# Attention scores from whole fp32 keys and queries instead of high and low fp32r parts

## The chip, the cores and the metric

The kernel runs as one program on the 8 NeuronCores of one Trainium2 chip. Each core has TensorE (PE: matrix products and transposes, into PSUM banks), ScalarE (ACT), VectorE (DVE), GpSimd (POOL) and a queue that starts transfers (SP). The metric is the device time in microseconds of the slowest core. The kernel before took 82.69 us, the median of 3 runs (82.26 to 83.11).

## The reference

`x` is (4, 1024, 128). The block is feed-forward, attention, feed-forward, each added to `x`:

```
x = x + 0.5 * ffn(layernorm(x))
x = x + attn(layernorm(x))
x = x + 0.5 * ffn(layernorm(x))

ffn(x):  h = s0 * (concat[x, -x] @ sign(k0)); h = 2*relu(h)
         h = s1 * (h @ sign(k1));             h = 2*relu(h)
         return s2 * (h @ sign(k2))
attn(x): q, k, v = x @ Wq.T + bq, x @ Wk.T + bk, x @ Wv.T + bv
         qk = q @ k.T
         theta = 0.5 + 0.2*sigmoid(qk) + 0.15*tanh(qk) + 0.1*relu(qk)
         return (softmax(theta) @ v) @ Wo.T + bo
```

The widths are 128, 512, 512, 128 in the feed-forward part and 128 in attention, with one head. `relu(qk)` stands in the exponent, so the scores are wanted nearly in full fp32.

## The kernel before

Core 2b + h has the queries of half h of batch entry b: 512 tokens, and it computes the first feed-forward part for all 1024 tokens of its entry, since it needs the keys of both halves. Tokens are in groups of 256 (g = 0 to 3; 4 and 5 are the two groups of its own half in the last feed-forward part), in tiles of 128 (j = 0 to 3 of each half h).

**Split products.** Each feed-forward activation is kept as two fp32r parts: ACT copies the PSUM bank into the high part, DVE subtracts it from the bank to get the low part, and PE multiplies both with the exact weights. The keys (L387 on ACT, L666 on DVE), the queries (L392, L673) and the folded query weights (L353, L573) are split in the same way. Of the product of two split factors three of the four parts are taken, `split_product` at L956: high by high, high by low, low by high, each one fp32r matmul. A tile of scores is 128 queries by 512 keys. There are 8 of them, (h, j), so 24 matmuls with 512 columns, and 6 with 256 columns for the two groups of queries.

**Attention.** Queries and keys are folded into one 128x128 matrix, so that the keys are the normalised tokens themselves, transposed on PE (L951) and copied out by ACT with 1 added. For each score tile DVE takes relu and the row's maximum (L680), ACT takes tanh of half the score (L399) and tanh of the score (L406), DVE adds them (L691, L697), PE transposes the sum (L980), ACT takes the exponential (L413), and PE multiplies it with the normalised tokens and a column of ones (L990). The operands of L990 are plain fp32.

**What sets the order.** Everything is written out by hand: one list of calls for each engine, and semaphores between them. No engine takes a step before the one ahead of it in its own list. The lists around the change:

```
PE:  ... queries(0) transpose_wo queries(1) transpose_ffn(3) fold_value scores(0,0) scores(0,1)
     scores(0,3) scores(0,2) transpose_keys(2) transpose_keys(3) fold_bias scores(1,1)
     transpose_theta(0,0) scores(1,0) scores(1,3) attend(0,0) transpose_theta(0,1) scores(1,2)
     transpose_theta(1,1) attend(0,1) ...
ACT: ... queries_high(0) wo_out queries_high(1) tanh_half(0,0) keys_high(2) tanh_full(0,1)
     keys_high(3) tanh_full(0,0) tanh_half(0,1) exps(0,0) out_bias_row ...
```

Keys 2 and 3 (the other half's tokens) are transposed only after the four score tiles of the first half, and ACT copies each out between two steps of the tanh work.

Of the kernel before, what the change touches and what calls it, by code (L numbers as in the profile page):

```python
# [9 lines left out]
ACT = mybir.ActivationFunctionType  # L10
F32 = mybir.dt.float32
F32R = mybir.dt.float32r
U8 = mybir.dt.uint8

P = 128
EPS = 1e-5
K_SIGMOID, K_TANH, K_RELU = 0.2, 0.15, 0.1
HI, LO = 0, 1
# [18 lines left out]
W_QUERY_BANK = 7  # L37
# [10 lines left out]
KEY_BANK = {0: 3, 1: 4, 2: 6, 3: 0}  # L48
QUERY_BANK = {0: 7, 1: 1}
S_BANK = {(0, 0): 7, (0, 1): 2, (0, 2): 4, (0, 3): 1, (1, 0): 7, (1, 1): 0, (1, 2): 7, (1, 3): 6}  # L50
# [20 lines left out]
FFN_OUT = [0, 1, 2, 3, 4]  # L71
KEY_HI = [0, 1, 2, 3]
QUERY_HI = [0, 1]
# [15 lines left out]
NORMALISE = [0, 1, 2, 3]  # L89
KEY_LO = [1, 0, 2, 3]  # L90
QUERY_LO = [0, 1]
RELU_MAX = [(0, 0), (0, 1), (1, 1), (0, 2), (0, 3), (1, 0), (1, 2), (1, 3)]
# [11 lines left out]
def macaron_kernel(nc, x, w, b, bo, k0, k1, k2, s, out):  # L104
    CHUNKS, CH, D = x.shape
# [6 lines left out]
    PAIR = 2 * P  # L112
# [14 lines left out]
    with ExitStack() as ctx:  # L127
        def sb(name, shape, dt=F32):
            return ctx.enter_context(nc.sbuf_tensor(name, shape, dt))

        def sem(name):
            return ctx.enter_context(nc.semaphore(name))

        def signal(name, order=(0,)):
            return Signal(sem(name), order)
# [19 lines left out]
        wo_t = sb("wo_t", [P, D])  # L155
        w_query = sb("w_query", [P, 2, D], F32R)
        w_val = sb("w_val", [P, D])
        out_bias = sb("out_bias", [P, D])
        ones = sb("ones", [P, P])
# [23 lines left out]

        key_t = sb("key_t", [P, 2, 2, CH], F32R)
        query_t = sb("query_t", [P, 2, CH], F32R)
        terms = sb("terms", [P, 2, NJ, CH])
# [11 lines left out]
        bank = [ctx.enter_context(nc.psum_tensor(f"bank_{i}", [P, CH], F32)) for i in range(8)]  # L198
# [12 lines left out]
        key_ps, query_ps, s_ps = signal("key_ps", TRANSPOSE_KEYS), signal("query_ps", QUERIES), signal("s_ps", SCORES)  # L211
# [3 lines left out]
        w1_rest = signal("w1_rest", W1_REST)  # L215
        wo_done, w_query_hi, out_bias_done = signal("wo_done"), signal("w_query_hi"), signal("out_bias_done")
        x_hi, h1_hi, h2_hi = signal("x_hi", X_HI), signal("h1_hi", H1_HI), signal("h2_hi", H2_HI)
        ffn_done, key_hi, query_hi = signal("ffn_done", FFN_OUT), signal("key_hi", KEY_HI), signal("query_hi", QUERY_HI)
        tanh_h_done, tanh_f_done = signal("tanh_h_done", TANH_HALF), signal("tanh_f_done", TANH_FULL)
# [6 lines left out]
        mag_step, scale_done, wb_step, wb_done = sem("mag_step"), signal("scale_done"), sem("wb_step"), signal("wb_done")  # L226
        w_query_done, w_val_done = signal("w_query_done"), signal("w_val_done")
        x_lo, h1_lo, h2_lo = signal("x_lo", X_LO), signal("h1_lo", H1_LO), signal("h2_lo", H2_LO)
        bn_done, ffn_stats_done = signal("bn_done", FFN_BN), signal("ffn_stats_done", FFN_STATISTICS)
        bn_1_done, stats_done = signal("bn_1_done", BN), signal("stats_done", STATISTICS)  # L230
        res_done, xn_ready, neg_mean_done = signal("res_done", RESIDUAL), signal("xn_ready", NORMALISE), signal("neg_mean_done", NORMALISE_ACT)
        key_done, query_done = signal("key_done", KEY_LO), signal("query_done", QUERY_LO)
        relu_done, shifted, theta_done = signal("relu_done", RELU_MAX), signal("shifted", SHIFT_ADD), signal("theta_done", ADD_TANH_FULL)
# [103 lines left out]
        def _(act):  # L337
# [12 lines left out]

            def w_query_high():
                act.wait_ge(*w_query_ps[0])
                nc.scalar.activation(w_query[:, HI, :], bank[W_QUERY_BANK][:, 0:D], ACT.Copy).then_inc(w_query_hi.sem, 1)  # L353

# [18 lines left out]
            def ffn_out(g):  # L373
                act.wait_ge(*y_ps[g])
                nc.scalar.activation(ffn_t[:, slot(g), :], bank[Y_BANK[g]][:, 0:PAIR], ACT.Copy).then_inc(ffn_done.sem, 1)
# [8 lines left out]
            def keys_high(g):  # L384
                cols = slice(g % 2 * PAIR, (g % 2 + 1) * PAIR)
                act.wait_ge(*key_ps[g])
                nc.scalar.activation(key_t[:, g // 2, HI, cols], bank[KEY_BANK[g]][:, 0:PAIR], ACT.Identity,  # L387
                                     bias=ones[:, 0:1]).then_inc(key_hi.sem, 1)

            def queries_high(g):  # L390
                act.wait_ge(*query_ps[g])
                nc.scalar.activation(query_t[:, HI, g * PAIR:(g + 1) * PAIR], bank[QUERY_BANK[g]][:, 0:PAIR],  # L392
                                     ACT.Copy).then_inc(query_hi.sem, 1)

# [60 lines left out]
            ffn_out(2)  # L455
            w_query_high()
            ffn_out(3)
# [55 lines left out]
        def _(dve):  # L513
# [56 lines left out]

            def w_query_low():
                dve.wait_ge(*w_query_hi[0])
                nc.vector.tensor_tensor(w_query[:, LO, :], bank[W_QUERY_BANK][:, 0:D], w_query[:, HI, :].bitcast(F32),  # L573
                                        ALU.subtract).then_inc(w_query_done.sem, 1)

            def w_val_sum():
                dve.wait_ge(*w_val_ps[0])
                nc.vector.scalar_tensor_tensor(w_val[:], bo_wide[:], 1.0 / D, bank[W_VAL_BANK][:, 0:D],
                                               ALU.mult, ALU.add).then_inc(w_val_done.sem, 1)
# [30 lines left out]
            def hidden_2(g, p):  # L610
                dve.wait_ge(*h2_hi[g, p])
                low, z = hidden_ap(g, p, h2, LO, Z2_BANK)
                high, _ = hidden_ap(g, p, h2, HI, Z2_BANK)
                nc.vector.scalar_tensor_tensor(low, z, 0.0, high.bitcast(F32), ALU.max, ALU.subtract).then_inc(h2_lo.sem, 1)  # L614
# [28 lines left out]
            def statistics(g):  # L643
                dve.wait_ge(*bn_1_done[g])
                dve.sem_inc(dve_gate, 1)
                for j in tiles(g):
                    last = nc.vector.bn_aggr(mean_var[:, j, :], stats[:, j, :])
                last.then_inc(stats_done.sem, 1)
# [8 lines left out]
            def negative_mean(g):  # L657
# [3 lines left out]
                                               ALU.mult, ALU.mult).then_inc(neg_mean_done.sem, 1)  # L661

            def keys_low(g):
                cols = slice(g % 2 * PAIR, (g % 2 + 1) * PAIR)
                dve.wait_ge(*key_hi[g])
                nc.vector.scalar_tensor_tensor(key_t[:, g // 2, LO, cols], bank[KEY_BANK[g]][:, 0:PAIR], 1.0,  # L666
                                               key_t[:, g // 2, HI, cols].bitcast(F32),
                                               ALU.add, ALU.subtract).then_inc(key_done.sem, 1)

            def queries_low(g):  # L670
                cols = slice(g * PAIR, (g + 1) * PAIR)
                dve.wait_ge(*query_hi[g])
                nc.vector.tensor_tensor(query_t[:, LO, cols], bank[QUERY_BANK[g]][:, 0:PAIR],  # L673
                                        query_t[:, HI, cols].bitcast(F32), ALU.subtract).then_inc(query_done.sem, 1)

# [88 lines left out]
            hidden_2(3, 0)  # L764
            keys_low(1)
            keys_low(0)
            w_query_low()
            residual(2)
            moments(2)
            statistics(2)  # L770
            queries_low(0)
            residual(3)
            queries_low(1)
            moments(3)
# [6 lines left out]
            shift_add(0, 0)  # L781
            keys_low(2)
            keys_low(3)
            add_tanh_full(0, 0)
# [55 lines left out]
        def _(pe):  # L840
            def take(free):

                if free:
                    pe.wait_ge(*free)
# [108 lines left out]

            def split_product(out_ap, lhs, rhs):
                for n, (a, b) in enumerate(((HI, HI), (HI, LO), (LO, HI))):
                    last = nc.tensor.matmul(out_ap, lhs(a), rhs(b), start=(n == 0), stop=(n == 2))  # L956
                return last

            def queries(g, free=None):
                cols = slice(g * PAIR, (g + 1) * PAIR)  # L960
                take(free)
                pe.wait_ge(*key_done[g])
                pe.wait_ge(*w_query_done[0])
                split_product(bank[QUERY_BANK[g]][:, 0:PAIR], lambda a: w_query[:, a, :],
                              lambda b: key_t[:, 0, b, cols]).then_inc(query_ps.sem, 1)

            def scores(h, j, free=None):
                take(free)
                pe.wait_ge(*query_done[j // 2])
                pe.wait_ge(*key_done[2 * h])  # L970
                pe.wait_ge(*key_done[2 * h + 1])
                split_product(bank[S_BANK[h, j]][:], lambda a: query_t[:, a, j * P:(j + 1) * P],
                              lambda b: key_t[:, h, b, :]).then_inc(s_ps.sem, 1)

# [183 lines left out]
```

## Time and profile before

| | us |
|---|---|
| median of 3 runs (lowest, highest) | 82.69 (82.26, 83.11) |
| the profiled execution, its whole time | 83.14 |
| its span, first to last instruction of the slowest core (core 3) | 81.0 |
| span of the fastest core (core 6) | 77.6 |
| busy on core 3: PE, DVE, ACT, POOL | 70.5, 55.5, 37.6, 14.5 |
| share of the chain of waits: PE, DVE, ACT, issue | 71%, 16%, 4%, 4% |

The profile is one execution. Its whole time is 2.1 us more than the span, for what lies before the first and behind the last instruction. The kernel has three stages: the first feed-forward part to about 35 us, attention to about 63 us, the last feed-forward part to 81 us. Engines in rows: PE is the matmul, PEld the weight load ahead of it. A row of a group gives start, length, engine, line, operation, output and inputs, shape and count; lengths of overlapping instructions are merged, so that the step from one instruction to the next is read from the starts of rows. "PEclk" is the TensorE clock granted, 1.00 for 2.4 GHz and 0.50 for 1.2 GHz.

### The profile page before, as it was taken

To read this page: it belongs to the slowest core of one execution; us is meant where nothing else is said; L and a number is where in the kernel's file an instruction comes from. 1 tells how busy PE (TensorE), PEld (TensorE's weight loads), DVE (VectorE), ACT (ScalarE), POOL (GpSimd) and SP (SyncE) were. 2 spreads that over 40 slices of the span, in tenths; PEclk is the share of its full clock that TensorE was granted. 3 is DMA by queue.
4 is the path that set the end of the run, shared out by engine and by line. 5 is a ranking of instruction groups with operands and counts; after the bars stand their busy time and mean duration, and the time that the engine had idled before them with its cause. 6 is when DMAs were issued, how large, how long until landed. Compare 5 with 4: busy or idle time off the path is not lost.

```text
span 81.0 us, 1515 instructions; the slowest of 8 cores (77.6 to 81.0 us)
## 1 busy us (share of the span) xinstructions
PE 70.5 (87%) x504; PEld 65.4 (81%) x504; DVE 55.5 (69%) x165; ACT 37.6 (46%) x83; POOL 14.5 (18%) x38
## 2 busy tenths in 40 slices
PE   5995999999999999999939704999999999999960
PEld 5952999999999999996637603999898898899760
DVE  1057357978928169989999995993989672771560
ACT  1421516778160126852394729708866333722400
POOL 4005001985200044004400600000000400050000
PEclk9999999999999999999999999659999999999999
DMA  0887300000000000000000000000000000000011
GB/s 17 233 142 192 65 0 0 0 8 4 0 0 0 0 0 0 8 0 0 0 0 0 0 0 4 0 8 0 0 0 0 4 0 8 0 0 0 0 65 65
DMA packets 2873, 1.67 MB, mean 21 GB/s; under 512 B 818, under 2 KB 2738, under 8 KB 2866
## 3 DMA queue, kind: packets, MB, share of 16 engines
q1 hardware_dynamic: 2592, 1.44, 7.5%
q10 hardware_dynamic: 274, 0.13, 0.5%
q8 instruction: 4, 0.07, 0.3%
q14 instruction: 3, 0.02, 0.1%
HBM read 1.31 MB, written 0.26 MB: 19 GB/s over the span
## 4 chain that ended last, share of the span: by engine, by line
PE 71%; DVE 16%; ACT 4%; issue 4%; ACTq 0%; DVEq 0%
PE bank L911 30%; PE bank L898 9%; PE bank L990 7%; PE bank L923 5%; PE bank L956 5%; PE bank L1006 4%; PE bank L980 3%; DVE terms L680 3%; DVE terms L697 2%; ACT tanh_f L406 2%; DVE terms L691 2%; DVE max_step L686 2%; PE bank L944 1%; PE bank L933 1%; PE bank L866 1%
## 5 line engine op out<-in xcount | busy, mean ns | idle before, releaser
L911 PE MATMUL bank<-h,w 128*128 128x256 f32 x192 | 26.4, 290 | 0.1
L911 PEld LDWEIGHTS bank<-h,w 128*128 128x128 f32 x192 | 24.5, 194 | 0.3 <-DVE h L608 0.3
L371 ACT ACTIVATE h<-bank 128x512 fp32r<-128x512 f32 x12 | 7.2, 598 | 11.1 <-PE bank L911 11.1
L614 DVE SCALAR_TENSOR_TENSOR h<-bank,h 128x512 fp32r<-128x512 f32 x12 | 8.1, 683 | 5.7 <-ACT h L371 5.6
L898 PE MATMUL bank<-x_t,w 128*128 128x256 f32 x48 | 8.8, 335 | 1.0 <-DVE w L540 0.9
L990 PE MATMUL bank<-xn_ones,p_t 128*128 128x130 f32 x64 | 9.5, 300 | 0.1
L608 DVE SCALAR_TENSOR_TENSOR h<-bank,h 128x512 fp32r<-128x512 f32 x12 | 8.1, 681 | 2.1 <-ACT h L366 2.0
L990 PEld LDWEIGHTS bank<-xn_ones,p_t 128*128 128x128 f32 x64 | 9.0, 215 | 0.5 <-ACT p_t L413 0.3
L366 ACT ACTIVATE h<-bank 128x512 fp32r<-128x512 f32 x12 | 6.8, 598 | 4.8 <-PE bank L898 4.8
L898 PEld LDWEIGHTS bank<-x_t,w 128*128 128x128 f32 x48 | 7.7, 235 | 1.6 <-DVE w L540 1.4
L980 PE MATMUL bank<-ident,terms 128*128 128x128 f32 x32 | 5.4, 305 | 3.3 <-ACT tanh_f L406 3.3
L956 PE MATMUL bank<-key_t,query_t 128*128 128x512 f32 x24 | 6.5, 406 | 1.3 <-DVE key_t L666 0.9
L980 PEld LDWEIGHTS bank<-ident,terms 128*128 128x128 f32 x32 | 4.1, 154 | 3.8 <-ACT tanh_f L406 3.5
L413 ACT ACTIVATE p_t<-bank 128x512 f32<-128x512 f32 x8 | 4.8, 604 | 4.9 <-PE bank L980 4.9
L285 POOL TENSOR_TENSOR token_scale<-ffn_mean_var,eps_mhalf 128x2 f32<-128x2 f32 x6 | 1.2, 200 | 31.4 <-DVE ffn_mean_var L601 31.4
L923 PE MATMUL bank<-h,w 128*128 128x256 f32 x40 | 6.8, 291 | 0.0
L399 ACT ACTIVATE tanh_h<-bank 128x512 f32<-128x512 f32 x8 | 4.8, 604 | 3.3 <-DVE terms L680 3.3
L956 PEld LDWEIGHTS bank<-key_t,query_t 128*128 128x128 f32 x24 | 4.2, 188 | 2.6 <-DVE key_t L666 1.0
L691 DVE SCALAR_TENSOR_TENSOR terms<-terms,row_max,tanh_h 128x512 f32<-128x512 f32 x8 | 5.9, 744 | 0.3 <-ACT tanh_h L399 0.3
L697 DVE SCALAR_TENSOR_TENSOR terms<-tanh_f,terms 128x512 f32<-128x512 f32 x8 | 5.4, 686 | 0.9 <-ACT tanh_f L406 0.7
L361 ACT ACTIVATE x_t<-bank 128x256 fp32r<-128x256 f32 x6 | 2.3, 384 | 7.5 <-PE bank L866 7.4
L923 PEld LDWEIGHTS bank<-h,w 128*128 128x128 f32 x40 | 5.4, 189 | 0.1
(93 smaller groups left out, 95.8 us busy)
## 6 DMA issues: line engine op xcount, KB each, us to landing
x_sb<-x_dram SPq DMA_DIRECT2D x2, 128.0 KB, 2.5
k_u<-k_dram SPq DMA_DIRECT2D x1, 256.0 KB, 4.6
x_sb<-x_dram SPq DMA_DIRECT2D x1, 256.0 KB, 5.6
w_raw<-w_dram SPq DMA_DIRECT2D x1, 256.0 KB, 5.1
out_dram<-x_sb SPq DMA_DIRECT2D x2, 128.0 KB, 1.9
k_u<-k_dram ACTq DMA_DIRECT2D x1, 128.0 KB, 3.0
bo_wide<-bo_dram SPq DMA_DIRECT2D x1, 64.0 KB, 6.2
k_u<-k_dram SPq DMA_DIRECT2D x1, 64.0 KB, 5.9
```

Of the source, the lines that this page charges most:

```text
L366: nc.scalar.activation(out_ap, z, ACT.Relu).then_inc(h1_hi.sem, 1)
L371: nc.scalar.activation(out_ap, z, ACT.Relu).then_inc(h2_hi.sem, 1)
L608: nc.vector.scalar_tensor_tensor(low, z, 0.0, high.bitcast(F32), ALU.max, ALU.subtract).then_inc(h1_lo.sem, 1)
L614: nc.vector.scalar_tensor_tensor(low, z, 0.0, high.bitcast(F32), ALU.max, ALU.subtract).then_inc(h2_lo.sem, 1)
L691: nc.vector.scalar_tensor_tensor(terms[:, h, j, :], terms[:, h, j, :], row_max[:, h, j:j + 1], tanh_h[:, j, :], ALU.subtract, ALU.add).the ...
L697: nc.vector.scalar_tensor_tensor(terms[:, h, j, :], tanh_f[:, j, :], K_TANH / (K_SIGMOID / 2), terms[:, h, j, :], ALU.mult, ALU.add).then_ ...
L898: last = nc.tensor.matmul(bank[Z1_BANK[g, p]][:, i * PAIR:(i + 1) * PAIR], weights, x_t[:, slot(g), part, :], start=(part == HI), stop=(pa ...
L911: last = nc.tensor.matmul(bank[Z2_BANK[g, p]][:, i * PAIR:(i + 1) * PAIR], w1[:, t, cols], h1[:, slot(g), part, t, :], start=(i == 0 and t ...
L923: last = nc.tensor.matmul(bank[Y_BANK[g]][:, 0:PAIR], w2[:, t, :], h2[:, slot(g), part, t, :], start=(t == 0 and part == HI), stop=(t == T ...
L956: last = nc.tensor.matmul(out_ap, lhs(a), rhs(b), start=(n == 0), stop=(n == 2))
L980: last = nc.tensor.transpose(bank[THETA_BANK[h, j]][:, cols], terms[:, h, j, cols], ident[:])
L990: last = nc.tensor.matmul(bank[ATT_BANK[h, j]][:, 0:VW], p_t[:, n % 4, t * P:(t + 1) * P], xn_ones[:, h * NJ + t, :], start=(t == 0), stop ...
```

## The change

Keys, queries and the folded query weights are kept whole, as plain fp32, in one copy that ACT makes. The seven DVE steps that made low parts are gone (`keys_low` four times, `queries_low` twice, `w_query_low`), with their places in DVE's list. Who waited for a low part now waits for ACT's copy. `split_product` is gone: each group of queries and each tile of scores is one fp32 matmul in the program, where three fp32r matmuls stood. The lists of PE, ACT and POOL keep their order.

```diff
-        w_query = sb("w_query", [P, 2, D], F32R)
+        w_query = sb("w_query", [P, D])
...
-        key_t = sb("key_t", [P, 2, 2, CH], F32R)
-        query_t = sb("query_t", [P, 2, CH], F32R)
+        key_t = sb("key_t", [P, 2, CH])
+        query_t = sb("query_t", [P, CH])
...
-        key_done, query_done = signal("key_done", KEY_LO), signal("query_done", QUERY_LO)
...
+        ffn_done, key_done, query_done = signal("ffn_done", FFN_OUT), signal("key_done", KEY_HI), signal("query_done", QUERY_HI)
...
             def keys_high(g):
                 cols = slice(g % 2 * PAIR, (g % 2 + 1) * PAIR)
                 act.wait_ge(*key_ps[g])
-                nc.scalar.activation(key_t[:, g // 2, HI, cols], bank[KEY_BANK[g]][:, 0:PAIR], ACT.Identity,
-                                     bias=ones[:, 0:1]).then_inc(key_hi.sem, 1)
+                nc.scalar.activation(key_t[:, g // 2, cols], bank[KEY_BANK[g]][:, 0:PAIR], ACT.Identity,
+                                     bias=ones[:, 0:1]).then_inc(key_done.sem, 1)
 
             def queries_high(g):
                 act.wait_ge(*query_ps[g])
-                nc.scalar.activation(query_t[:, HI, g * PAIR:(g + 1) * PAIR], bank[QUERY_BANK[g]][:, 0:PAIR],
-                                     ACT.Copy).then_inc(query_hi.sem, 1)
+                nc.scalar.activation(query_t[:, g * PAIR:(g + 1) * PAIR], bank[QUERY_BANK[g]][:, 0:PAIR],
+                                     ACT.Copy).then_inc(query_done.sem, 1)
...
-            def w_query_low():
-                dve.wait_ge(*w_query_hi[0])
-                nc.vector.tensor_tensor(w_query[:, LO, :], bank[W_QUERY_BANK][:, 0:D], w_query[:, HI, :].bitcast(F32),
-                                        ALU.subtract).then_inc(w_query_done.sem, 1)
...
-            def keys_low(g):
-                cols = slice(g % 2 * PAIR, (g % 2 + 1) * PAIR)
-                dve.wait_ge(*key_hi[g])
-                nc.vector.scalar_tensor_tensor(key_t[:, g // 2, LO, cols], bank[KEY_BANK[g]][:, 0:PAIR], 1.0,
-                                               key_t[:, g // 2, HI, cols].bitcast(F32),
-                                               ALU.add, ALU.subtract).then_inc(key_done.sem, 1)
-
-            def queries_low(g):
-                cols = slice(g * PAIR, (g + 1) * PAIR)
-                dve.wait_ge(*query_hi[g])
-                nc.vector.tensor_tensor(query_t[:, LO, cols], bank[QUERY_BANK[g]][:, 0:PAIR],
-                                        query_t[:, HI, cols].bitcast(F32), ALU.subtract).then_inc(query_done.sem, 1)
...
             hidden_2(2, 1)
             hidden_2(3, 0)
-            keys_low(1)
-            keys_low(0)
-            w_query_low()
             residual(2)
             moments(2)
             statistics(2)
-            queries_low(0)
             residual(3)
-            queries_low(1)
             moments(3)
...
             w_val_sum()
             shift_add(0, 0)
-            keys_low(2)
-            keys_low(3)
             add_tanh_full(0, 0)
...
-            def split_product(out_ap, lhs, rhs):
-                for n, (a, b) in enumerate(((HI, HI), (HI, LO), (LO, HI))):
-                    last = nc.tensor.matmul(out_ap, lhs(a), rhs(b), start=(n == 0), stop=(n == 2))
-                return last
-
             def queries(g, free=None):
                 cols = slice(g * PAIR, (g + 1) * PAIR)
                 take(free)
                 pe.wait_ge(*key_done[g])
                 pe.wait_ge(*w_query_done[0])
-                split_product(bank[QUERY_BANK[g]][:, 0:PAIR], lambda a: w_query[:, a, :],
-                              lambda b: key_t[:, 0, b, cols]).then_inc(query_ps.sem, 1)
+                nc.tensor.matmul(bank[QUERY_BANK[g]][:, 0:PAIR], w_query[:], key_t[:, 0, cols], start=True,
+                                 stop=True).then_inc(query_ps.sem, 1)
 
             def scores(h, j, free=None):
                 take(free)
                 pe.wait_ge(*query_done[j // 2])
                 pe.wait_ge(*key_done[2 * h])
                 pe.wait_ge(*key_done[2 * h + 1])
-                split_product(bank[S_BANK[h, j]][:], lambda a: query_t[:, a, j * P:(j + 1) * P],
-                              lambda b: key_t[:, h, b, :]).then_inc(s_ps.sem, 1)
+                nc.tensor.matmul(bank[S_BANK[h, j]][:], query_t[:, j * P:(j + 1) * P], key_t[:, h, :], start=True,
+                                 stop=True).then_inc(s_ps.sem, 1)
```

DVE's list from the first two score tiles (L680 before, L659 now) to the second `shift_add` (L691 before, L670 now; L697 and L676 are `add_tanh_full`), before:

```order
L680 TENSOR_SCALAR terms,row_max<-bank 128x512 x2
L653 TENSOR_SCALAR xn_ones<-x_sb,mean_var,rstd 128x128 x2
L578 SCALAR_TENSOR_TENSOR w_val<-bo_wide,bank 128x128
L691 SCALAR_TENSOR_TENSOR terms<-terms,row_max,tanh_h 128x512
L666 SCALAR_TENSOR_TENSOR key_t<-bank,key_t 128x256 x2
L697 SCALAR_TENSOR_TENSOR terms<-tanh_f,terms 128x512
L691 SCALAR_TENSOR_TENSOR terms<-terms,row_max,tanh_h 128x512
```

and now:

```order
L659 TENSOR_SCALAR terms,row_max<-bank 128x512 x2
L645 TENSOR_SCALAR xn_ones<-x_sb,mean_var,rstd 128x128 x2
L570 SCALAR_TENSOR_TENSOR w_val<-bo_wide,bank 128x128
L670 SCALAR_TENSOR_TENSOR terms<-terms,row_max,tanh_h 128x512
L676 SCALAR_TENSOR_TENSOR terms<-tanh_f,terms 128x512
L670 SCALAR_TENSOR_TENSOR terms<-terms,row_max,tanh_h 128x512
```

The two low key parts between `shift_add` and `add_tanh_full` are gone; nothing else moved. ACT's list of the changed kernel, from the first two key copies (L384) over the queries (L389) to the tanh steps (L396 of half the score, L403 of the score):

```order
L384 ACTIVATE key_t<-bank,ones 128x256 x2
L372 ACTIVATE ffn_t<-bank 128x256
L350 ACTIVATE w_query<-bank 128x128
L372 ACTIVATE ffn_t<-bank 128x256
L389 ACTIVATE query_t<-bank 128x256
L346 ACTIVATE wo_t<-bank 128x128
L389 ACTIVATE query_t<-bank 128x256
L396 ACTIVATE tanh_h<-bank 128x512
L384 ACTIVATE key_t<-bank,ones 128x256
L403 ACTIVATE tanh_f<-bank 128x512
L384 ACTIVATE key_t<-bank,ones 128x256
L403 ACTIVATE tanh_f<-bank 128x512
```

It is the list of before with other line numbers: the copy of keys 2 still stands between the first two tanh steps, the copy of keys 3 ahead of the third.

## Rows read from the trace of the kernel before

**Rows 1.** Spans of cores, with the mean granted TensorE clock.
```profile
core 3: 81.0 us, clock 0.979
...
core 6: 77.6 us, clock 0.975
```

**Rows 2.** Chain of waits of core 3, 35 to 51 us: start, length, what.
```profile
35.17 0.62 DVE x_sb L620 x2
...
36.74 0.38 DVE query_t L673
...
37.22 2.99 PE bank L956 x12
...
42.31 0.52 DVE terms L697
...
50.29 0.96 PE bank L956 x3
```

**Rows 3.** Timeline of PE, core 3.
```profile
35.37 0.52 PE L956 MATMUL bank<-key_t,w_query 128*128 128x256 f32 x3
35.73 0.27 PE L872 MATMUL bank<-ident,w_raw 128*128 128x128 f32 x1
...
36.62 0.46 PE L884 MATMUL bank<-wo_t,w_bias 128*128 128x128 f32 x2
37.22 2.99 PE L956 MATMUL bank<-key_t,query_t 128*128 128x512 f32 x12
40.04 0.38 PE L951 MATMUL bank<-ident,xn_ones 128*128 128x128 f32 x2
...
49.31 0.66 PE L980 MATMUL bank<-ident,terms 128*128 128x128 f32 x4 [3.26 <-ACT tanh_f L406]
50.29 0.96 PE L956 MATMUL bank<-key_t,query_t 128*128 128x512 f32 x3 [0.32 <-ACT tanh_h L399]
51.09 0.84 PE L980 MATMUL bank<-ident,terms 128*128 128x128 f32 x4
51.73 1.94 PE L990 MATMUL bank<-xn_ones,p_t 128*128 128x130 f32 x8
53.46 1.06 PE L980 MATMUL bank<-ident,terms 128*128 128x128 f32 x4
54.31 2.16 PE L990 MATMUL bank<-xn_ones,p_t 128*128 128x130 f32 x16
```

**Rows 4.** Timeline of PE, core 3, from 54.96 us: twelve and the next group.
```profile
54.96 1.51 PE L990 MATMUL bank<-xn_ones,p_t 128*128 128x130 f32 x12
56.30 0.93 PE L980 MATMUL bank<-ident,terms 128*128 128x128 f32 x7
```

**Rows 5.** Groups of DVE by line, 33 to 43 us: busy us, mean ns.
```profile
L666 DVE SCALAR_TENSOR_TENSOR key_t<-bank,key_t 128x256 fp32r<-128x256 f32 x4 | 1.5, 415 | 0.1
...
L673 DVE TENSOR_TENSOR query_t<-bank,query_t 128x256 fp32r<-128x256 f32 x2 | 0.8, 399 | 0.0
...
L573 DVE TENSOR_TENSOR w_query<-bank,w_query 128x128 fp32r<-128x128 f32 x1 | 0.3, 282 | 0.0
```

**Rows 6.** Timeline of ACT, core 3.
```profile
40.46 0.48 ACT L387 ACTIVATE key_t<-bank,ones 128x256 fp32r<-128x256 f32 x1 [0.23 <-PE bank L951]
...
41.69 0.59 ACT L406 ACTIVATE tanh_f<-bank 128x512 f32<-128x512 f32 x1
```

**Rows 7.** Timeline of DVE, core 3.
```profile
40.84 0.74 DVE L691 SCALAR_TENSOR_TENSOR terms<-terms,row_max,tanh_h 128x512 f32<-128x512 f32 x1
```

**Rows 8.** Windows of core 3: PE, PEld, DVE, ACT, POOL busy, PEclk.
```profile
47.89:51.30 3.41, 1.67 (x9) 1.25 (x10) 2.40 (x6) 2.64 (x7) 0.00 (x0) 1.00 0.01 2
51.30:54.71 3.41, 3.41 (x18) 3.41 (x17) 3.41 (x7) 0.92 (x4) 0.00 (x0) 0.50 0.02 5
```

**Rows 9.** Windows of core 5, the same columns.
```profile
46.20:49.64 3.44, 2.92 (x10) 2.26 (x11) 2.66 (x5) 2.67 (x7) 0.00 (x0) 0.50 0.01 2
49.64:53.05 3.41, 3.41 (x18) 3.41 (x17) 2.59 (x6) 0.83 (x2) 0.00 (x0) 0.50 0.02 5
```

More of the change, by code:

```diff
@@ L89 @@
 NORMALISE = [0, 1, 2, 3]
-KEY_LO = [1, 0, 2, 3]
-QUERY_LO = [0, 1]
 RELU_MAX = [(0, 0), (0, 1), (1, 1), (0, 2), (0, 3), (1, 0), (1, 2), (1, 3)]
@@ L215, in macaron_kernel @@
         w1_rest = signal("w1_rest", W1_REST)
-        wo_done, w_query_hi, out_bias_done = signal("wo_done"), signal("w_query_hi"), signal("out_bias_done")
+        wo_done, w_query_done, out_bias_done = signal("wo_done"), signal("w_query_done"), signal("out_bias_done")
         x_hi, h1_hi, h2_hi = signal("x_hi", X_HI), signal("h1_hi", H1_HI), signal("h2_hi", H2_HI)
-        ffn_done, key_hi, query_hi = signal("ffn_done", FFN_OUT), signal("key_hi", KEY_HI), signal("query_hi", QUERY_HI)
+        ffn_done, key_done, query_done = signal("ffn_done", FFN_OUT), signal("key_done", KEY_HI), signal("query_done", QUERY_HI)
         tanh_h_done, tanh_f_done = signal("tanh_h_done", TANH_HALF), signal("tanh_f_done", TANH_FULL)
@@ L226, in macaron_kernel @@
         mag_step, scale_done, wb_step, wb_done = sem("mag_step"), signal("scale_done"), sem("wb_step"), signal("wb_done")
-        w_query_done, w_val_done = signal("w_query_done"), signal("w_val_done")
+        w_val_done = signal("w_val_done")
         x_lo, h1_lo, h2_lo = signal("x_lo", X_LO), signal("h1_lo", H1_LO), signal("h2_lo", H2_LO)
@@ L349, in wo_out, with w_query_out @@
                 nc.scalar.activation(wo_t[:], bank[WO_BANK][:, 0:D], ACT.Copy).then_inc(wo_done.sem, 1)
-            def w_query_high():
+            def w_query_out():
                 act.wait_ge(*w_query_ps[0])
-                nc.scalar.activation(w_query[:, HI, :], bank[W_QUERY_BANK][:, 0:D], ACT.Copy).then_inc(w_query_hi.sem, 1)
+                nc.scalar.activation(w_query[:], bank[W_QUERY_BANK][:, 0:D], ACT.Copy).then_inc(w_query_done.sem, 1)
             def out_bias_row():
@@ L455, in _ @@
             ffn_out(2)
-            w_query_high()
+            w_query_out()
             ffn_out(3)
```

## The prediction, written before the changed kernel ran

> **What bounds the kernel now.** I read the spans of the cores first. Core 3 needs 81.0 us, core 6 77.6 [rows 1]; the metric is the slowest, so everything below is core 3. Second the shares of the chain of waits on the page: PE 71%, DVE 16%, ACT 4%. A change that takes work from DVE and may give some to PE must therefore be followed along the chain, stretch by stretch. Third the chain itself where the change works [rows 2]. From 35.17 us it goes DVE residual, DVE statistics, the low part of the first queries at 36.74, and only then PE with twelve score passes from 37.22. Behind them it passes through the transposes of keys 2, ACT's key copies and tanh steps, to DVE's `add_tanh_full` at 42.31, and stays with DVE and ACT until 50.29, where PE takes over with the last score tile but one in the way of everything (scores(1,2)) and holds the chain until about 58.7. So three of the 24 score passes are on the chain near 50 us, twelve near 37, and the other nine are beside DVE work.
>
> **What a whole fp32 product costs.** The trace has no fp32 matmul with 512 columns. It has L990, whole fp32 with 130 columns: the program has four to a tile and the trace eight, so one whole product is two passes. At full clock twelve passes start between 54.96 and 56.30 [rows 4]: 1.34 / 12 = 0.112 us each. Is that the columns or the weight load, which is always 128 wide? At half clock eight passes take 53.46 - 51.73 = 1.73, 0.216 each, and the four one-pass transposes of 128 columns 54.31 - 53.46 = 0.85, 0.213 each [rows 3]. The ratio 1.02 is that of 130 to 128 columns, which the weight load would not show. I take the columns to be the limit and scale: 0.112 x 512 / 130 = 0.440 a pass, **0.88 us a whole score product**. The twelve fp32r passes take 40.04 - 37.22 = 2.82; less 0.08 for a slower first one, 0.229 each, so three are **0.69 us**. The upper end is a first pass with 0.11 more, as the three from 50.29 show (51.09 - 50.29 = 0.80 against 0.69). The lower end is a whole pass no dearer than an fp32r pass of the same width: 2 x 0.229 = 0.46, if the 0.112 of L990 was the weight load after all. I take 0.88, because the half-clock rows speak for columns, and keep 0.46 for the range.
>
> The Trainium skill says the same in another count (FP8 and Floating Point Precision, TensorE Precision Notes): true fp32 is four passes through the array, high and low of either side. Counted as four passes of the fp32r price, 4 x 0.229, a product would be 0.92 instead of 0.88, and the sum below 0.84 us instead of 0.67. It speaks against this change: three of the four parts were what the kernel computed before.
>
> **Part 1, queries and the start of the scores.** A group of queries was three passes, 35.73 - 35.37 = 0.36 [rows 3], and becomes two of 0.112 x 256 / 130 = 0.22, 0.44 together: 0.08 later. ACT copies the queries, then Wo, and `fold_value` on PE waits for Wo: 36.62 becomes 36.70. It is itself a whole fp32 product, two passes, about 0.3 until the array is free: 37.00. Here the scores used to wait for the low part of the queries, 36.74 + 0.38 on DVE, until 37.22 [rows 2]. That wait is gone, since ACT's copy of the queries lands near 36.4. Gain: **-0.22 us**. The low keys 0 and 1 and the low query weights, 2 x 0.415 + 0.28 of DVE time [rows 5], gain nothing: the residual step behind them waits for transposes of PE until 35.17, which move by nothing. Nor does anything ahead of 35 us change.
>
> **Part 2, the four score tiles of the first half.** Four whole products from 37.00 end at 37.00 + 4 x 0.88 = 40.52. The transposes of keys 2 stand behind them in PE's list and started at 40.04: **+0.48 us net** of part 1. ACT's copy of keys 2 waited for them, 0.23 idle [rows 6], and the two tanh steps and the copy of keys 3 run back to back behind it, so `tanh_full(0,0)` moves from 41.69 to 42.17 and ends at 42.76.
>
> **Part 3, DVE's relief.** The low parts of keys 2 and 3 stood on DVE between 41.50 (behind `shift_add` at 40.84 [rows 7]) and 42.31. Taking them away looks like 0.8 us. But `add_tanh_full(0,0)`, next in the list, needs ACT's `tanh_full(0,0)`, which ended at 41.69 + 0.59 = 42.28 [rows 6]: it started 0.03 behind that. DVE is merely idle there from now on, and by part 2 for longer, until 42.8. All seven DVE steps together, 4 x 0.415 + 2 x 0.40 + 0.28 = 2.7 us busy [rows 5], leave only the 0.22 of part 1. What is late next is ACT, behind PE. scores(1,1) used to wait for the low part of keys 3 near 42.3; it now waits for ACT's copy, 0.48 late but without DVE's 0.4 behind it, so it starts when it did.
>
> **Part 4, 42.8 to 50.8.** DVE and ACT pass the chain between them and every step moves by 0.48. PE's tiles scores(1,1), (1,0), (1,3) are 0.2 dearer each, and are wanted by DVE about a microsecond or more behind their end: nothing. PE's idle stretch of 3.26 us ahead of 49.31 [rows 3] covers them; without it they would cost 0.6.
>
> **Part 5, scores(1,2).** It starts at 50.77 and is on the chain, with nothing beside it. 0.80 becomes 0.11 + 0.88 = 0.99: **+0.19 us**. From there PE is the chain and the list has no more changed products; the shift stays to the end.
>
> **Sum:** -0.22 + 0.70 + 0.19 = +0.67 us (0.70 being 0.48 + 0.22); with 0.08 for a slower first pass in part 2, 0.75. I take 0.7. The profiled execution stands at 83.14, 0.45 over the median of 82.69. The forecast against the median is 82.69 + 0.7 = **83.4 us**, against the profiled execution's own time 83.8.
>
> **Rivals.**
> *Cheap passes.* A whole product is 0.46. Then keys 2 are transposed by 38.9, but keys 3 wait for DVE to normalise them (after 40), so the ACT chain gains only about 0.3, and scores(1,2) 0.11 + 0.46 against 0.80, 0.23. 82.69 - 0.5 = 82.2. For it: the transposes, with one pass and 128 columns, take nearly the same as a pass of L990. Against it: the half-clock ratio above.
> *The clock is spared.* Behind PE's idle stretch the clock is at half from 51.30 to 54.71 [rows 8], while PE is the chain; 3.41 us at half cost about 1.7. PE does more between 43 and 46 now, and the idle stretch shrinks by 0.4. If that keeps the clock at 2.4 GHz: 82.69 + 0.7 - 1.7 = 81.7, faster than before. It decides if PE's granted clock stays 1.00 right through 46 to 55 us. Against it: cores 3 and 5 both show such a stretch behind the idle one [rows 8, 9], and in core 3 the next products now begin 0.48 later and nearer to 51.30.
> *Half clock twice.* Core 5 has two such stretches in a row, 46.20 to 53.05 [rows 9]. With scores(1,2) later the slowest core may get the second as well, +1.7: 82.69 + 0.7 + 1.7 = 85.1. Against it: in core 3 PE is busy without a gap from 51.30 on.
>
> **Chances.** Forecast 0.68 (its own range 83.0 to 84.0, from 0.92 or 0.85 a product and runs of a kernel that differ by 0.85 us); cheap passes 0.10; clock spared 0.12; half clock twice 0.10. The range 81.8 to 84.2 holds nearly all of the forecast, the cheap passes and part of the spared clock, and leaves the double stretch out: 0.8. A measurement of this kernel tells about 1%, 0.83 us, from no change: 81.9 to 83.5 is "the same". The forecast lies just inside, so it gives 0.28 of its 0.68 to slower. Slower: 0.28 + 0.10 = 0.38. Same: 0.38 + 0.09 + 0.03 = 0.50. Faster: 0.09 + 0.03 = 0.12.
>
> **What would show it.** Two passes in the trace for each score product, 0.44 us from start to start. The first score pass 0.2 us earlier after `fold_value` with no wait for DVE. ACT's copy of keys 2 idle longer before it, and DVE idle ahead of `add_tanh_full(0,0)` for over a microsecond. The later score tiles without a waiter; scores(1,2) to the transposes behind it 1.0 us. A pass near 0.23, or a granted clock that stays full past 46 us, would prove me wrong, and so would DVE still busy right up to `add_tanh_full(0,0)`.

## The result, and the profile after

The changed kernel took 83.47 us (median of 11 runs) against 83.00 us for the kernel before (11 runs, these beside them). The ratio is **1.0065, 95% interval 1.0038 to 1.0093**: 0.54 us slower (0.32 to 0.77). The forecast was 0.7 slower, 83.4. Medians are of all executions; the ratios, here and below, leave out those in which one half of the chip ran at a lower clock than the other or that took over 1.5% longer than the fastest, which leaves ten of these eleven, three of the six of e5, three of the five of e6 and two of the six of e7.

The profiled execution took 83.41 us, its slowest core, core 6, 81.2. First the page of this profile, busy time of the engines (before: PE 70.5, PEld 65.4, DVE 55.5):

```profile
PE 71.5 (88%) x494; PEld 63.2 (78%) x494; DVE 53.4 (66%) x158; ACT 37.6 (46%) x83; POOL 14.5 (18%) x38
```

PE has ten instructions less (20 passes for 30) and is busy 1.0 us longer; DVE has seven instructions and 2.1 us less. Core 6 reaches the queries 0.19 us earlier than core 3 did in the profile of before (35.18 against 35.37). That is not the change: on cores that run the first layer at full speed the queries start at 32.75 in the profile of before (core 6) and at 32.74 in this one (core 4). The last section shows how such cores differ from the slow ones. So I count from the first query product. The timeline of PE, core 6, answers to [rows 3]:

```profile
35.18 0.59 PE L931 MATMUL bank<-key_t,w_query 128*128 128x256 f32 x2
35.62 0.27 PE L844 MATMUL bank<-ident,w_raw 128*128 128x128 f32 x1
...
36.51 0.46 PE L856 MATMUL bank<-wo_t,w_bias 128*128 128x128 f32 x2
36.81 3.61 PE L939 MATMUL bank<-key_t,query_t 128*128 128x512 f32 x8
40.25 0.61 PE L923 MATMUL bank<-ident,xn_ones 128*128 128x128 f32 x4
...
42.14 1.10 PE L939 MATMUL bank<-key_t,query_t 128*128 128x512 f32 x2 [1.04 <-ACT key_t L384]
...
49.50 0.66 PE L947 MATMUL bank<-ident,terms 128*128 128x128 f32 x4 [2.91 <-ACT tanh_f L403]
50.48 1.70 PE L939 MATMUL bank<-key_t,query_t 128*128 128x512 f32 x2 [0.32 <-ACT tanh_h L396]
51.97 1.06 PE L947 MATMUL bank<-ident,terms 128*128 128x128 f32 x4
```

Eight passes start between 36.81 and 40.25: 0.430 each, 0.86 a whole product. The transposes of keys 2 stand behind them.

ACT and DVE at the same place, which answer to [rows 6] and [rows 7] (timelines of core 6):

```profile
40.67 0.47 ACT L384 ACTIVATE key_t<-bank,ones 128x256 f32<-128x256 f32 x1 [0.87 <-PE bank L923]
41.04 0.59 ACT L403 ACTIVATE tanh_f<-bank 128x512 f32<-128x512 f32 x1
41.52 0.48 ACT L384 ACTIVATE key_t<-bank,ones 128x256 f32<-128x256 f32 x1
41.88 0.61 ACT L403 ACTIVATE tanh_f<-bank 128x512 f32<-128x512 f32 x1
```
```profile
40.41 0.74 DVE L670 SCALAR_TENSOR_TENSOR terms<-terms,row_max,tanh_h 128x512 f32<-128x512 f32 x1
42.51 0.69 DVE L676 SCALAR_TENSOR_TENSOR terms<-tanh_f,terms 128x512 f32<-128x512 f32 x1 [1.36 <-ACT tanh_f L403]
```

ACT waits 0.87 for the keys where it waited 0.23, and the whole relief of DVE is 1.36 us of waiting ahead of `add_tanh_full(0,0)`. The two windows that hold the end of PE's idle stretch and what follows, core 6 (the columns of [rows 8]):

```profile
46.00:50.00 4.00, 1.09 (x10) 0.82 (x8) 3.28 (x9) 2.02 (x5) 0.13 (x1) 1.00 0.00 0
50.00:55.00 5.00, 4.68 (x22) 3.56 (x21) 4.71 (x9) 2.26 (x6) 0.00 (x0) 0.66 0.02 5
```

The granted clock behind the idle stretch is 0.66 in the mean of 50 to 55 us on this core, as before: the clock was not spared. All eight cores of this profile have such a stretch somewhere between 44 and 56 us.

All profiles together, in us from the start of the first query product on the slowest core (scores(1,2) is the product that PE's part of the chain begins with):

| kernel | first score | transposes of keys 2 | tanh_full(0,0) | scores(1,2) |
|---|---|---|---|---|
| before | 1.85 | 4.67 | 6.32 | 14.92 |
| changed | 1.63 | 5.07 | 6.70 | 15.30 |
| DVE's part alone | 1.48 | 4.34 | 6.00 | 14.60 |
| PE's part alone | 1.86 | 5.36 | 6.99 | 15.76 |
| changed, keys 2 early | 1.62 | 3.40 | 6.22 | 14.82 |
| before, keys 2 early | 1.86 | 3.65 | 6.34 | 14.95 |

### The profile page after: what moved, and what is told of

Same layout as the page of the kernel before. It is cut to its first block, busy times and chain, and to the rows that moved or that the text cites. A ratio compares the mean times of both kernels' runs of the same rounds, so it can differ in the third digit from the quotient of the medians.

```text
span 81.2 us, 1488 instructions; the slowest of 8 cores (79.5 to 81.2 us)
## 1 busy us (share of the span) xinstructions
PE 71.5 (88%) x494; PEld 63.2 (78%) x494; DVE 53.4 (66%) x158; ACT 37.6 (46%) x83; POOL 14.5 (18%) x38
## 4 chain that ended last, share of the span: by engine, by line
PE 74%; DVE 14%; ACT 4%; issue 4%; ACTq 0%; DVEq 0%
PE bank L883 29%; PE bank L870 9%; PE bank L957 7%; PE bank L939 6%; PE bank L895 6%; PE bank L973 4%; PE bank L947 3%; DVE terms L659 3%; DVE terms L676 2%; ACT tanh_f L403 2%; DVE terms L670 2%; PE bank L916 2%; DVE max_step L665 2%; PE bank L905 1%; PE bank L931 1%
## 5 line engine op out<-in xcount | busy, mean ns | idle before, releaser
L939 PE MATMUL bank<-key_t,query_t 128*128 128x512 f32 x16 | 8.3, 643 | 1.4 <-ACT key_t L384 1.0
L676 DVE SCALAR_TENSOR_TENSOR terms<-tanh_f,terms 128x512 f32<-128x512 f32 x8 | 5.4, 687 | 2.2 <-ACT tanh_f L403 2.1
L396 ACT ACTIVATE tanh_h<-bank 128x512 f32<-128x512 f32 x8 | 4.8, 606 | 2.9 <-DVE terms L659 2.9
L670 DVE SCALAR_TENSOR_TENSOR terms<-terms,row_max,tanh_h 128x512 f32<-128x512 f32 x8 | 5.9, 745 | 0.3 <-ACT tanh_h L396 0.3
L939 PEld LDWEIGHTS bank<-key_t,query_t 128*128 128x128 f32 x16 | 2.7, 189 | 3.7 <-issue 1.4
```

The costliest lines, as they stand in the source:

```text
L670: nc.vector.scalar_tensor_tensor(terms[:, h, j, :], terms[:, h, j, :], row_max[:, h, j:j + 1], tanh_h[:, j, :], ALU.subtract, ALU.add).the ...
L676: nc.vector.scalar_tensor_tensor(terms[:, h, j, :], tanh_f[:, j, :], K_TANH / (K_SIGMOID / 2), terms[:, h, j, :], ALU.mult, ALU.add).then_ ...
L939: nc.tensor.matmul(bank[S_BANK[h, j]][:], query_t[:, j * P:(j + 1) * P], key_t[:, h, :], start=True, stop=True).then_inc(s_ps.sem, 1)
```

## The experiments

Every ratio is to the kernel before, run beside it on the same chip. The first four ran together, then four, then four.

### The two parts of the change, each alone

`e1_dve_part_alone`: the changed kernel, with fp32r tiles and three equal passes. It leaves out both products with low parts (the high one is computed three times in their place), so it shows times only. The edit of the queries is the same.

```diff
...
-        key_t = sb("key_t", [P, 2, CH])
+        key_t = sb("key_t", [P, 2, CH], F32R)
...
-                nc.tensor.matmul(bank[S_BANK[h, j]][:], query_t[:, j * P:(j + 1) * P], key_t[:, h, :], start=True,
-                                 stop=True).then_inc(s_ps.sem, 1)
+                for n in range(3):
+                    last = nc.tensor.matmul(bank[S_BANK[h, j]][:], query_t[:, j * P:(j + 1) * P], key_t[:, h, :],
+                                            start=(n == 0), stop=(n == 2))
+                last.then_inc(s_ps.sem, 1)
```

> The changed kernel, but each product is three fp32r passes, all of the high parts (the two products with low parts are replaced by repeats of the first): the seven DVE steps are gone and PE does the three passes of before. Theory (PE and the place of keys 2 decide, DVE's relief is idle time): only the 0.22 us at the first scores is gained, nothing at keys 2 and 3: ratio 0.997, -0.2 us. Rival (DVE's relief counts in full behind shift_add): -0.2 and 0.8 more, ratio 0.988.

Measured: 0.9998 (0.9958 to 1.0039). The rival's 0.988 is excluded; 0.997 and no change are not told apart by this. Its trace shows what became of the relief, on DVE and in the row of ACT that it waits for (core 0):

```profile
41.62 0.69 DVE L676 SCALAR_TENSOR_TENSOR terms<-tanh_f,terms 128x512 f32<-128x512 f32 x1 [0.73 <-ACT tanh_f L403]
```
```profile
39.76 0.47 ACT L384 ACTIVATE key_t<-bank,ones 128x256 fp32r<-128x256 f32 x1 [0.22 <-PE bank L923]
...
41.00 0.59 ACT L403 ACTIVATE tanh_f<-bank 128x512 f32<-128x512 f32 x1
```

The two low-key steps, 0.8 us, became 0.73 us of waiting. What is gained is the earlier first score, 1.48 against 1.85 in the table, and it is carried on as 0.32. The first score is 0.15 earlier than in the changed kernel, and 0.09 of that is the shorter group of queries (three passes in 0.35 us here, two in 0.44 there). The timed runs do not show the 0.32; their interval just reaches it.

`e2_pe_part_alone`: the kernel before with whole products; the low parts go to tiles of their own.

```diff
-        key_t = sb("key_t", [P, 2, 2, CH], F32R)
+        key_t = sb("key_t", [P, 2, CH])
+        key_lo = sb("key_lo", [P, 2, CH], F32R)
...
-                nc.vector.scalar_tensor_tensor(key_t[:, g // 2, LO, cols], bank[KEY_BANK[g]][:, 0:PAIR], 1.0,
+                nc.vector.scalar_tensor_tensor(key_lo[:, g // 2, cols], bank[KEY_BANK[g]][:, 0:PAIR], 1.0,
...
-                split_product(bank[S_BANK[h, j]][:], lambda a: query_t[:, a, j * P:(j + 1) * P],
-                              lambda b: key_t[:, h, b, :]).then_inc(s_ps.sem, 1)
+                nc.tensor.matmul(bank[S_BANK[h, j]][:], query_t[:, j * P:(j + 1) * P], key_t[:, h, :], start=True,
+                                 stop=True).then_inc(s_ps.sem, 1)
```

> The kernel before with whole products; the seven DVE steps stay in place and write tiles that nobody reads, and PE still waits for them. Theory: 4 tiles x (0.86 - 0.69) = 0.69 at keys 2 and 0.19 at scores(1,2), no gain at the first scores: +0.9 us, ratio 1.011. Rival (the later PE is hidden beside DVE work): +0.2 from scores(1,2) alone, ratio 1.002.

Measured: 1.0117 (1.0092 to 1.0142), +0.97 us. The dearer products are not hidden, and the rival's 1.002 is excluded. Timeline of PE, core 0:

```profile
35.16 0.59 PE L962 MATMUL bank<-key_t,w_query 128*128 128x256 f32 x2
...
37.02 3.67 PE L970 MATMUL bank<-key_t,query_t 128*128 128x512 f32 x8
40.52 0.60 PE L954 MATMUL bank<-ident,xn_ones 128*128 128x128 f32 x4
...
42.87 1.10 PE L970 MATMUL bank<-key_t,query_t 128*128 128x512 f32 x2 [1.53 <-DVE key_lo L669]
43.81 0.60 PE L978 MATMUL bank<-ident,terms 128*128 128x128 f32 x4
```

Keys 2 are transposed 0.69 later (5.36 against 4.67), the sum forecast. scores(1,2) is 0.84 later: here scores(1,1), ending at 43.81, also delays the transposes behind it, which I had not counted. DVE's part alone and PE's part alone nearly add up: -0.32 and +0.84 at scores(1,2) make +0.52, and both together gave +0.38. From `tanh_full(0,0)` to scores(1,2) this kernel needs 8.77, the others in the table 8.60. These 0.17 are that product scores(1,1), which in the changed kernel does not wait for DVE.

### The place of keys 2

`e3_keys2_early` on the changed kernel, `e4_keys2_early_before` on the one before, the same edit:

```diff
             scores(0, 1, free=res_done[3])
+            transpose_keys(2, free=h1_lo[3, 1])
             scores(0, 3, free=query_done[1])
             scores(0, 2, free=key_done[1])
-            transpose_keys(2, free=h1_lo[3, 1])
             transpose_keys(3, free=h1_lo[1, 1])
```

> The changed kernel with transpose_keys(2) moved on PE from behind the four score tiles of the first half to behind the second. Theory: ACT copies keys 2 at 39.7 and no longer waits for the four dear tiles; next in its way are keys 3, transposed behind the tiles at 40.5, so tanh_full(0,0) comes 0.6 us earlier and the end too: ratio to the kernel before 1.000, 0.6 us under the changed kernel. Rival (the loss is in the dearer products anywhere on PE): nothing, ratio 1.0065 as the changed kernel.

> The same move in the kernel before. Theory: keys 3 wait for DVE to normalise them until 40.7 there, and DVE is busy until 42.3 anyway, so the move gives nothing: ratio 1.000. Rival (the order is simply better): -0.4 us, ratio 0.995.

Measured: 0.9963 (0.9924 to 1.0002) and 0.9992 (0.9971 to 1.0014). By the timed runs the move takes about 0.8 us from the changed kernel, give or take 0.4, and nothing from the one before. ACT in the changed kernel with keys 2 early (core 0):

```profile
39.61 0.47 ACT L384 ACTIVATE key_t<-bank,ones 128x256 f32<-128x256 f32 x1
39.97 0.60 ACT L403 ACTIVATE tanh_f<-bank 128x512 f32<-128x512 f32 x1
40.94 0.47 ACT L384 ACTIVATE key_t<-bank,ones 128x256 f32<-128x256 f32 x1 [0.37 <-PE bank L923]
41.31 0.59 ACT L403 ACTIVATE tanh_f<-bank 128x512 f32<-128x512 f32 x1
```

ACT no longer waits for keys 2; it waits 0.37 for keys 3. `tanh_full(0,0)` comes at 6.22 in the table where it came at 6.70, 0.48 earlier (0.6 expected), and scores(1,2) comes 0.48 earlier too. So a good part of the loss lay in what stood behind the dearer products, not in the products themselves. In the kernel before the same move gains nothing at `tanh_full(0,0)`: ACT waits 0.24 for keys 3, and DVE is busy with the two low key parts right up to `add_tanh_full` (e4, core 7, DVE and then ACT):

```profile
41.71 0.75 DVE L666 SCALAR_TENSOR_TENSOR key_t<-bank,key_t 128x256 fp32r<-128x256 f32 x2
42.52 0.69 DVE L697 SCALAR_TENSOR_TENSOR terms<-tanh_f,terms 128x512 f32<-128x512 f32 x1
```
```profile
41.53 0.47 ACT L387 ACTIVATE key_t<-bank,ones 128x256 fp32r<-128x256 f32 x1 [0.24 <-PE bank L951]
```

### What is on the chain, and the clock

`e5_twice_12`, `e6_twice_10_13`: one or two products computed twice into the same bank. The edit of e5; e6 has `((1, 0), (1, 3))` for the tiles:

```diff
-                nc.tensor.matmul(bank[S_BANK[h, j]][:], query_t[:, j * P:(j + 1) * P], key_t[:, h, :], start=True,
-                                 stop=True).then_inc(s_ps.sem, 1)
+                for n in range(2 if (h, j) == (1, 2) else 1):
+                    last = nc.tensor.matmul(bank[S_BANK[h, j]][:], query_t[:, j * P:(j + 1) * P], key_t[:, h, :],
+                                            start=True, stop=True)
+                last.then_inc(s_ps.sem, 1)
```

> The changed kernel with the one product scores(1,2) computed twice. Theory (PE is the chain from there): its whole price, 2 x 0.43, is added: +0.86 us to the changed kernel, ratio to the kernel before 1.017. Rival (there is slack behind it): under +0.3, ratio under 1.010.

> The changed kernel with scores(1,0) and scores(1,3), ahead of PE's idle stretch, computed twice, 1.7 us more PE work. Theory: the idle stretch of 2.9 us takes it: 0 against the changed kernel if the clock behind the stretch is as it was, ratio 1.0065. Rival (PE's busier time ahead keeps the clock at 2.4 GHz behind the stretch): -1.7 us, ratio 0.986.

Measured, e5: 1.0152 (1.0079 to 1.0226), 0.7 us over the changed kernel, but the interval still holds the rival's 1.010. The profile settles it. From scores(1,2) to the first layer of the last stage, core 0 needs 62.13 - 49.94 = 12.19; e6 and e7 need 10.23 there at full clock. Of the difference, 1.10 is the half clock (0.50 granted for 2.21 us from 49.94 on, PE busy all the time), and 0.86 is left, the whole price: scores(1,2) is on the chain without slack.

Measured, e6: **0.9851 (0.9781 to 0.9920)**, the rival's 0.986 and not my 1.0065. 1.7 us of useless products ahead of the idle stretch make the kernel 1.8 us faster than the changed one. Timeline and windows of PE, core 3:

```profile
43.88 3.60 PE L940 MATMUL bank<-key_t,query_t 128*128 128x512 f32 x8
47.31 1.06 PE L959 MATMUL bank<-xn_ones,p_t 128*128 128x130 f32 x8
49.56 0.66 PE L949 MATMUL bank<-ident,terms 128*128 128x128 f32 x4 [1.20 <-ACT tanh_f L403]
50.54 1.12 PE L940 MATMUL bank<-key_t,query_t 128*128 128x512 f32 x2 [0.32 <-ACT tanh_h L396]
51.51 0.60 PE L949 MATMUL bank<-ident,terms 128*128 128x128 f32 x4
```
```profile
46.00:50.00 4.00, 2.80 (x16) 1.85 (x14) 3.28 (x9) 2.01 (x5) 0.19 (x1) 1.00 0.00 0
50.00:55.00 5.00, 4.68 (x36) 3.93 (x34) 4.71 (x10) 3.67 (x11) 0.00 (x0) 1.00 0.02 5
```

The idle stretch is 1.20 us instead of 2.91, and the clock stays at 1.00 behind it, here and on the seven other cores: 36 matmuls between 50 and 55 us, where the changed kernel has 22. scores(1,2) now takes 51.51 - 50.54 = 0.97, the 0.99 of the forecast.

`e7_warm`, `e8_warm_before`: fillers instead of repeated products, on either kernel. `keep_warm(n, b)` is n matmuls of zeros, 128x128 in bf16, into bank b.

```diff
+            keep_warm(45, 5)
             transpose_theta(0, 1, free=tanh_f_done[1, 1])
```

> The changed kernel with 45 small matmuls of zeros (as the 30 at its start, into a bank that is free) in PE's idle stretch ahead of transpose_theta(0,1). They fill about 2.7 us at 0.06 each and delay nobody. Theory of the clock (PE's idle stretch brings the half clock that follows): the granted clock stays 1.00 from 46 to 55 us and the chain is 1.7 us shorter, ratio 0.986. Rival (the half clock comes whatever PE does there, or zeros do not count): ratio 1.0065 as the changed kernel, or up to 1.015 if they run late.

> The same 45 small matmuls in the kernel before, whose idle stretch is 3.3 us. Theory of the clock: ratio 0.979, -1.7 us. Rival: 1.000, or up to 1.01 if they run late.

Measured: 0.9851 (0.9761 to 0.9941) and 0.9790 (0.9725 to 0.9854). Changed kernel with fillers, core 4:

```profile
46.33 2.67 PE L973 MATMUL bank<-zeros 128*128 128x128 bf16 x45
49.42 0.66 PE L947 MATMUL bank<-ident,terms 128*128 128x128 f32 x4 [0.41 <-ACT tanh_f L403]
```
```profile
50.00:55.00 5.00, 4.68 (x35) 4.08 (x35) 4.71 (x10) 3.62 (x10) 0.00 (x0) 1.00 0.00 2
```

Zeros do as well as real products: both give 0.985 (with intervals of 0.7 and 0.9% either way), and in both profiles the way from scores(1,2) to the first layer of the last stage is 10.23 us, where it was 11.89. Two quite different ways to fill the idle stretch, on two kernels, remove the half clock behind it on all eight cores of each profile. So the half clock here needs the idle stretch. The next section shows that the stretch alone is not enough for it.

### Combinations, and a version that beats both

```diff
+            keep_warm(8)
             average_weights()
+            keep_warm(7)
             layer_0(0, 0, free=w0_done[0])
```

is the edit (bank as in the 30 fillers at the very start) of `e10_before_both_warm`, `e11_early_both_warm` and `e12_start_warm`; `e9_early_warm` has the edits of e3 and e7.

> The changed kernel with keys 2 transposed behind the second score tile and the 45 small matmuls in PE's idle stretch. Theory (both act on one chain, so they add): ratio 0.9963 - 0.0214 = 0.975, 0.004 under the same fillers in the kernel before (0.979). Rival (they overlap, since what comes earlier ahead of the stretch only makes it longer): 0.979 to 0.985.

> The kernel before with the 45 small matmuls in the idle stretch, and 8 and 7 more in PE's two waits at the start (ahead of average_weights and of the first layer). Theory (the late cores are those whose clock fell back or rose late because of these waits): all cores have 2.4 GHz from about 6 us on and the slowest comes to the 76.6 us of the best: ratio 0.950. Rival (the rise is decided before, or the fillers delay the first layer by up to 0.8): 0.979 to 0.990.

> The changed kernel with keys 2 early and both sets of small matmuls. Theory: 0.004 under the kernel before with both sets, ratio 0.946. Rival (the start is as in the rival of the other): 0.975 to 0.985.

> The changed kernel with only the 15 small matmuls at the start. Theory: every core is like the best of now (77.2 with the stretch at 2.4 GHz, 78.2 with half clock behind it, against 81.2): ratio 1.0065 - 0.036 = 0.970. Rival (they do nothing to the clock): 1.006 to 1.015.

| run | median, us | ratio | interval |
|---|---|---|---|
| e9: changed, keys 2 early, fillers in the stretch | 81.35 | 0.9792 | 0.9751 to 0.9833 |
| e10: before, both sets of fillers | 79.58 | 0.9588 | 0.9541 to 0.9636 |
| e11: changed, keys 2 early, both sets | 80.02 | 0.9618 | 0.9570 to 0.9666 |
| e12: changed, fillers at the start | 81.50 | 0.9786 | 0.9745 to 0.9826 |

All four missed their theory. e9 came out at the near edge of its rival (0.979), and 0.975 lies at the very end of its interval. The profiles say more. From the first query product to the first layer of the last stage, at full clock on the core named, the kernels need:

| kernel | profile, core | us |
|---|---|---|
| before | e8, 7 | 25.03 |
| before | e10, 5 | 25.04 |
| changed | e7, 4 | 25.54 |
| changed, keys 2 early | e9, 2 | 25.04 |
| changed, keys 2 early | e11, 5 | 25.04 |

So at full clock the change costs 0.51 and the earlier keys 2 give all of it back, but no more. The move and the fillers do add up. What was wrong in my sum for e9, and in placing e11 under e10, was the price of the move: 0.0102 or 0.85 us, taken from the timed runs of e3, where these profiles give 0.50.

The fillers at the start work, but less than expected: 2.8% against the changed kernel instead of 3.6%. Six of the eight cores of e12 still have a mean clock of 0.974 to 0.978 and a half-clock stretch near 50 us. Cores 5 and 7 do not, though PE idles there as long as in the others (core 5, timeline and window):

```profile
47.05 0.66 PE L947 MATMUL bank<-ident,terms 128*128 128x128 f32 x4 [2.91 <-ACT tanh_f L403]
```
```profile
49.00:54.00 5.00, 4.92 (x44) 4.71 (x42) 4.98 (x11) 3.58 (x11) 0.00 (x0) 1.00 0.01 3
```

What decides it from core to core, no run here shows.

**The best kernel is e10, the split products of before with fillers at both places, 4.1% faster than before.** In its profiled execution the cores all end within 0.7 us of one another (spans, the view of [rows 1]; these are the lowest and the highest):

```profile
core 0: 76.6 us, clock 0.994
...
core 5: 77.3 us, clock 1.000
```

I had expected 0.950 from the 76.6 us of the best core. The fillers delay the first layer of core 5 to 7.99 us, against 7.57 on the fast core in the last section; that is 0.4 of the 0.7 us between 77.3 and 76.6, and of the kind that the rival named. The rest stays open. And a late core can still turn up: two of the six executions took 80.4 and 80.5 us, with a core at 78.2 or 78.3. Whole products do not win here either: e11, with the better order for them, is not under e10, and the two intervals overlap.

## Why the prediction was right, and where not

The direction, the mechanism and the size held. Some terms were off by up to a tenth of a microsecond in either direction, and the clock's share in part 5 was not seen.

- **A whole product.** Forecast 0.88 us from the 130-column rows, measured 0.86 (0.430 a pass for 0.440). The column argument from the half-clock rows was right, the cheap-pass rival (0.46) wrong. The rows give about two cycles of the clock to a column of a whole pass: 130 columns in 0.216 us at 1.2 GHz are 260 cycles, 512 in 0.430 at 2.4 GHz are 1032. By two cycles exactly a long pass would be 0.427, so it has hardly any overhead; I had scaled that of the short passes with the length. An fp32r pass of 512 columns, 0.229, is 550 cycles, about one a column. The sum by four of those, 0.92 a product, was too dear by 0.06.
- **The four passes.** The Trainium skill counts four passes through the array for true fp32 (FP8 and Floating Point Precision, TensorE Precision Notes). The trace agrees if each of its two instructions counts for two: 0.86 us is 3.75 times an fp32r pass.
- **Part 1.** Forecast -0.22; measured 1.63 against 1.85, -0.22.
- **Part 2.** Forecast +0.48 net, measured +0.40 (5.07 against 4.67); the miss is the price of eight passes, 8 x 0.01.
- **Part 3.** DVE's relief worth nothing behind `shift_add`: right, 1.36 us of waiting, and e1 excludes the 1% that it would have been worth. What moved was ACT, waiting for PE.
- **Part 4.** Every step carried over by the same amount: +0.40 at the transposes, +0.38 at `tanh_full(0,0)` and at scores(1,2). scores(1,1) started as before (6.96 against 7.02). That its length could reach the chain, which e2 showed with 0.17 us, I had not priced; in the changed kernel it doesn't.
- **Part 5.** Forecast 0.99 us for scores(1,2); the profile has 51.97 - 50.48 = 1.49, since the half clock began in the middle of it. At full clock it is 0.97 (e6). From its start to the first layer of the last stage the kernel before needed 61.93 - 50.29 = 11.64, the changed one 62.37 - 50.48 = 11.89: +0.25 for the 0.19. At full clock this way is 10.10 before (60.54 - 50.44, e8, core 7) and 10.23 changed (60.62 - 50.39, e7, core 4). So the product itself is worth 0.13 there, and the other 0.12 are a half clock that costs 1.66 instead of 1.54. I had the product at 0.19 and this at nothing.
- **Sum.** 0.38 + 0.25 = 0.63 in the profiles, 0.54 (0.32 to 0.77) measured, 0.7 forecast. Two misses of opposite sign, 0.08 in part 2 and 0.06 in part 5, nearly cancel. That 83.4 met 83.47 so closely is in part luck: the forecast stood on 82.69, three runs of the kernel before, and eleven runs gave 83.00. Two slips in the working changed nothing: five products dearer by 0.036 make the other sum 0.85 and not 0.84, and the parts that the chances are added from give the forecast 0.66 and the cheap passes 0.12 where 0.68 and 0.10 are stated.
- **The clock.** "Spared" did not happen, and half clock twice did, but in core 4, whose span is 79.6, not in the slowest one. The price of 1.7 us for the stretch was right (1.8 timed in e6, 1.7 in e8, 1.66 and 1.54 in the profiles). I set 0.12 for "spared" because the idle stretch shrinks by only 0.35 us; 1.7 us more work in it did spare the clock (e6).

## What to carry to other kernels

Before trading VectorE work for TensorE work, look at what stands behind the dearer instructions in TensorE's own list and who waits for that: here four dear products pushed back two transposes, and moving those up gave the loss back, while the relieved engine merely waited. A product of two fp32r parts by three passes is cheaper on TensorE than the whole fp32 product (0.69 against 0.86 us), so it pays only if TensorE is what is waited for and VectorE has room for the low parts; with the keys in the better order the two kernels came out even (25.04 us in the table). And when a stage leaves TensorE idle for some 3 us, look at the granted clock behind it first: filling the gap was worth three times what this change cost.

## What the runs showed of the hardware

The half clock at 50 us comes with the idle stretch ahead of it. In the profiles of e6 to e11, where the stretch is short or filled, all eight cores have a granted clock of 1.00 from 44 to 56 us, and 45 matmuls of zeros are enough for it. With the stretch of 2.9 us left in, most cores fall to half clock, but not all (two of eight in e12 kept 1.00).

A low clock at the start explains the spans. In the profile after, cores 6 and 4 differ by 1.6 us although they run the same program; the first layer shows it (PE's timeline, core 6, then core 4):

```profile
7.86 3.75 PE L870 MATMUL bank<-x_t,w 128*128 128x256 f32 x16 [0.89 <-DVE w L537]
```
```profile
7.57 2.13 PE L870 MATMUL bank<-x_t,w 128*128 128x256 f32 x16 [0.89 <-DVE w L537]
```

The same sixteen matmuls take 3.75 us on one core and 2.13 on the other. The first is the pace of 1.2 GHz: core 0 of this profile takes 3.49 for them with a granted clock of 0.50 from 8 to 10 us. On core 6 the clock column itself reads 1.00 there, so for that core the low clock is inferred from the pace, and its mean clock does not show it. Which cores are late differs from run to run, and the kernel's time is that of the unluckiest of eight. The profile of before has the same: 2.14 for these matmuls on core 6 (span 77.6) and 3.75 on core 3 (81.0) [rows 1]. So the change could be read to 0.1 us only after counting from a common point. With PE's waits at the start filled, all eight cores of e10's profile and of e12's take 2.13 or 2.14. It does not always work, as a core of e11's profile shows (core 6, span 78.7, the others at most 77.1):

```profile
8.42 2.99 PE L870 MATMUL bank<-x_t,w 128*128 128x256 f32 x16
```

Core 4 of the profile after in turn has two half-clock stretches in a row, where the slowest core had one (windows of core 4):

```profile
46.31:49.72 3.41, 2.65 (x6) 1.44 (x7) 2.40 (x5) 2.81 (x7) 0.00 (x0) 0.50 0.01 2
49.72:53.13 3.41, 3.41 (x16) 3.21 (x15) 2.86 (x6) 0.60 (x1) 0.00 (x0) 0.50 0.00 0
```
